# Gains sent with the key weights, the first split of x shared by two engines, and new orders of work

## The edit

The 32 columns of gains and nulls are no longer a load of their own: they are the tail of each row of the first key weights' load, and the load of the position network's input goes behind the first two loads of query weights. Of the four high parts of the first x, VectorE now makes two. The first keys and values are summed in `bank_p` instead of `bank_t`, whose x is still being read, so their high-by-high products no longer wait for the first low parts. The second filler is 8 transposes, not 17. GpSimd places its pads between the two first deviations. Behind the start the calls of all four engines are put in another order, with the same calls in all.

```diff
-        raw = sb("raw", [P, KC * QKV])
+        raw = sb("raw", [P, KC * QKV + COLUMNS])
...
-        cols_sb = sb("cols_sb", [P, COLUMNS])
+        cols_sb = raw[:, KC * QKV:KC * QKV + COLUMNS]
...
+        def keys_values_of(s):
+
+            return (bank_p if s == 0 else bank_t)[:, 0:2 * P]
...
+            def load_keys_and_columns():
+                sp.dma_start(raw[:, KC * INNER:KC * QKV + COLUMNS], keys_columns).then_inc(wkv_loaded[0], 16)
...
             load_x(0)
             load_x(1)
-            load_columns()
-            sp.dma_start(net_in_sb, net_in).then_inc(net_in_loaded, 16)
-            load_wkv(0)
+            load_keys_and_columns()
             load_wq(0, 0)
             load_wq(0, 1)
+            sp.dma_start(net_in_sb, net_in).then_inc(net_in_loaded, 16)
             load_bias0(0)
...
             constants()
             x_deviation(0)
+            pads()
             x_deviation(1)
             first_key_weights()
-            pads()
...
                 act.wait_ge(xt_psum, 2)
-                act.wait_ge(columns_loaded, 16)
-                for c in range(KC):
+                act.wait_ge(wkv_loaded[0], 16)
+                for c in range(KC // 2):
                     act.activation(xt_h[:, 0, c, :], first_x(c), ACT.Copy, scale=g_in_sb[:, 0, c:c + 1])\
                         .then_inc(xt_h_ready, 2)
...
             copy_keys(0)
             copy_queries(0, 1)
+            copy_queries(0, 2)
             copy_keys_values(0)
+            exps(0, 0)
             net_tanh(0, TP1, bank_o)
-            exps(0, 0)
-            copy_queries(0, 2)
             copy_queries(0, 3)
...
             def first_null():
 
-                dve.wait_ge(columns_loaded, 16)
+                dve.wait_ge(wkv_loaded[0], 16)
...
             def split_first_x():
 
+                dve.wait_ge(xt_psum, 2)
+                dve.wait_ge(wkv_loaded[0], 16)
+                for c in range(KC // 2, KC):
+                    dve.tensor_scalar(xt_h[:, 0, c, :], first_x(c), g_in_sb[:, 0, c:c + 1], None, ALU.mult).then_inc(xt_h_ready, 2)
+                dve.wait_ge(xt_h_ready, 2 * KC)
                 for c in range(KC):
-                    dve.wait_ge(xt_h_ready, KC * (1 + 2 * c // KC))
                     last = dve.scalar_tensor_tensor(out=xt_l[:, 0, c, :], in0=first_x(c), scalar=g_in_sb[:, 0, c:c + 1],
                                                     in1=xt_h[:, 0, c, :].bitcast(F32), op0=ALU.mult, op1=ALU.subtract)
...
             x_stats(0)
             x_stats(1)
-            halve_gains()
             first_null()
...
             take_mask(0)
-            null_key(0)
+            halve_gains()
             net_first()
             weights(0, 2)
+            null_key(0)
+            weights(0, 3)
             net_norm(RSTD1, bank_o[:, :])
-            weights(0, 3)
...
-                to = bank_t[:, 0:2 * P]
+                to = keys_values_of(0)
                 pe.wait_ge(w_h_ready, 1)
-                pe.wait_ge(xt_ready, 1)
                 pe.wait_ge(xt_h_ready, 2 * KC)
                 for c in range(KC):
                     pe.matmul(to, wh[c], xh[c], start=c == 0, stop=False)
+                pe.wait_ge(xt_ready, 1)
                 for c in range(KC // 2):
                     pe.matmul(to, wh[c], xl[c], start=False, stop=False)
...
             def transpose_p(n, g):
 
                 pe.wait_ge(p_ready[g], n + 1)
+                if n == 0 and g == 0:
+                    pe.wait_ge(kt_ready, 1)
+                    pe.wait_ge(kvt_copied, 1)
...
             idle(20)
             transpose_x(0)
             transpose_x(1)
-            idle(17)
+            idle(8)
             project_first_keys_values()
             net_positions()
...
             project_queries(0, 2, 0)
+            project_queries(0, 2, 1)
+            scores(0, 0)
             transpose_keys_values(0)
-            scores(0, 0)
+            project_queries(0, 3, 0)
             net_transposes(CEN1, bank_o)
-            project_queries(0, 2, 1)
-            project_queries(0, 3, 0)
             project_queries(0, 3, 1)
...
```

More of the change, by code:

```diff
@@ L121, in flat, with build @@
     return v.rearrange("(a n) -> a n", a=1)
-def build(nc, x, bias0, columns, rows, masks, wq, wkv, wo, g_out, net_in, w1, b1, w2, out):
+def build(nc, x, bias0, keys_columns, rows, masks, wq, wkv, wo, g_out, net_in, w1, b1, w2, out):
     table = nc.dram_tensor("bias_table", (H, HALF, TABLE_WIDTH), F32, kind="Internal").ap()
@@ L638, in _ @@
             masked_bias(1, 1)
+            masked_bias(1, 2)
+            normalise(0, 3)
+            normalise(1, 0)
+            masked_bias(1, 3)
             net_deviation(MV2, VE2)
[L640 to L643, removed]
             masked_bias(2, 0)
+            normalise(1, 1)
             masked_bias(2, 1)
-            normalise(1, 1)
             normalise(1, 2)
+            masked_bias(2, 2)
             normalise(1, 3)
-            masked_bias(2, 2)
+            normalise(2, 0)
             masked_bias(2, 3)
-            normalise(2, 0)
+            normalise(2, 1)
             masked_bias(3, 0)
-            masked_bias(3, 1)
-            normalise(2, 1)
             y_deviation(0)
             normalise(2, 2)
+            masked_bias(3, 1)
             normalise(2, 3)
@@ L672, in _ @@
             x_deviation(7)
+            masked_bias(4, 0)
             masked_bias(4, 1)
@@ L679, in _ @@
             masked_bias(4, 3)
+            normalise(4, 1)
+            query_norms(2, 1, 0)
             masked_bias(5, 0)
-            normalise(4, 1)
             normalise(4, 2)
             masked_bias(5, 1)
-            masked_bias(5, 2)
-            key_norms(3)
             query_norms(2, 1, 1)
             normalise(4, 3)
+            key_norms(3)
+            masked_bias(5, 2)
             masked_bias(5, 3)
@@ L696, in _ @@
             query_norms(3, 0, 1)
+            masked_bias(6, 3)
             normalise(5, 3)
+            y_deviation(4)
             normalise(6, 0)
-            masked_bias(6, 3)
-            masked_bias(7, 0)
             query_norms(3, 1, 0)
             normalise(6, 1)
+            masked_bias(7, 0)
             normalise(6, 2)
             masked_bias(7, 1)
+            normalise(6, 3)
+            query_norms(3, 1, 1)
             masked_bias(7, 2)
-            normalise(6, 3)
-            y_deviation(4)
-            query_norms(3, 1, 1)
             normalise(7, 0)
+            masked_bias(7, 3)
             normalise(7, 1)
-            masked_bias(7, 3)
-            y_deviation(5)
             normalise(7, 2)
             normalise(7, 3)
+            y_deviation(5)
             y_deviation(6)
@@ L817, in copy_keys @@
                     of = slice(0, DH) if layer_of_pair(s) == 0 else r
-                    last = act.activation(kt[r, :, half, 2:LOW], bank_t[of, 0:2 * P].rearrange("p (a t) -> p a t", a=2),
+                    last = act.activation(kt[r, :, half, 2:LOW], keys_values_of(s)[of, :].rearrange("p (a t) -> p a t", a=2),
                                           ACT.Copy, scale=DH ** -0.5 if layer_of_pair(s) == 0 else 1.0)
@@ L879, in _ @@
             split_x(3)
+            output_weights(0, 0)
             exps(0, 3)
-            output_weights(0, 0)
+            copy_p(0, 2)
+            exps(1, 0)
+            split_o(0, 0)
             output_weights(0, 2)
             copy_queries(1, 0)
-            copy_p(0, 2)
-            exps(1, 0)
             exps(1, 1)
-            split_o(0, 0)
-            copy_keys_values(1)
             copy_keys(1)
             copy_p(0, 3)
+            exps(1, 2)
+            weights(1, KEYS)
             net_tanh(1, TP2, bank_y)
-            exps(1, 2)
             copy_queries(1, 1)
+            exps(1, 3)
             copy_p(1, 0)
+            copy_keys_values(1)
+            output_weights(0, 4)
+            copy_p(1, 1)
+            split_o(0, 1)
+            exps(2, 0)
+            copy_p(1, 2)
             copy_queries(1, 2)
-            output_weights(0, 4)
-            weights(1, KEYS)
-            exps(1, 3)
+            copy_queries(1, 3)
             output_weights(0, 6)
-            split_o(0, 1)
-            copy_p(1, 1)
-            exps(2, 0)
+            copy_p(1, 3)
+            exps(2, 1)
+            split_o(1, 0)
             weights(1, 0)
[L904 to L908, removed]
+            copy_p(2, 0)
             exps(2, 2)
-            weights(1, 1)
-            copy_p(2, 0)
             exps(2, 3)
+            split_o(1, 1)
             copy_p(2, 1)
-            split_o(1, 1)
-            copy_p(2, 2)
             exps(3, 0)
             split_o(2, 0)
+            copy_p(2, 2)
+            weights(1, 1)
             copy_p(2, 3)
@@ L920, in _ @@
             split_o(2, 1)
+            split_x(4)
             copy_p(3, 0)
-            split_x(4)
+            exps(3, 2)
             copy_p(3, 1)
             split_x(5)
-            exps(3, 2)
+            exps(3, 3)
+            copy_p(3, 2)
             split_o(3, 0)
```

(225 more changed lines are left out.)

63 lines of the change are left out of this document (25 added, 38 removed).

## The computation

```python
x = x + _L0(x, fside, mask_BxS_bk0, ...)      # x: 32 x 128 x 512
x = x + _L1(x, mask_BxS_bf1, ...)
# each layer, with the causal and key masks:
xn = layernorm(x, g_in)
q, (k, v) = xn @ Wq, xn @ Wkv                 # 16 heads of 64; one key and value head; a null key and value ahead
# L1: q = l2norm(q) * q_scale, k = l2norm(k) * k_scale, scores * 8; L0: scores * 64 ** -0.5
p = softmax(q @ k.T + bias)                   # L0: given bias, L1: w0 -> ln, silu -> w1 -> ln, silu -> w2
out = layernorm((p @ v) @ Wo, g_out)
```

## Baseline

| what | before |
|---|---|
| time, median of 3 runs | 177.33 us |
| profiled execution's own time | 177.81 us |
| its span on the slowest core (core 1) | 176.0 us |
| spans of the 8 cores | 174.4 to 176.0 us |
| TensorE busy (fillers counted) | 167.2 us, 95% |
| VectorE, ScalarE, GpSimd busy | 127.0, 117.6, 104.5 us |
| TensorE's share of the chain that ended last | 89% |
| TensorE waiting for normalised x (two waits, longest 1.3 us) | 1.8 us |
| TensorE's scores waiting for copied queries (one wait) | 0.6 us |

### Profiler output for the unedited kernel

The page is one execution under the profiler, slowest core; times in us unless marked ns, Lnnn a source line. Parts: engine busy times, 40 slices in busy tenths (PEclk is TensorE's granted clock), DMA queues, the critical chain, the costliest instruction groups (busy, mean ns, idle before and its releaser), DMA issues.

```text
span 176.0 us, 4079 instructions; the slowest of 8 cores (174.4 to 176.0 us)
## 1 busy us (share of the span) xinstructions
PE 167.2 (95%) x1227; PEld 138.7 (79%) x1227; DVE 127.0 (72%) x461; ACT 117.6 (67%) x407; POOL 104.5 (59%) x188
## 2 busy tenths in 40 slices
PE   6799998999999999999999998999999999999980
PEld 6698997589979778777897895999967677677780
DVE  1568887979338589886793695569878997693474
ACT  3182665898799795854984186398999765978200
POOL 1527995666661975672235023795999989884011
PEclk9999999999999999999999999999999999999998
DMA  5999991000599836820000006000000000010111
GB/s 84 267 290 325 322 337 51 6 0 0 169 247 356 146 46 123 221 89 4 0 2 0 0 4 236 6 4 0 0 4 2 0 2 4 0 60 4 60 60 61
DMA packets 8137, 15.79 MB, mean 90 GB/s; under 512 B 1970, under 2 KB 4658, under 8 KB 7476
## 3 DMA queue, kind: packets, MB, share of 16 engines
q1 hardware_dynamic: 7972, 15.47, 30.5%
q10 hardware_dynamic: 144, 0.07, 0.1%
HBM read 13.70 MB, written 1.84 MB: 88 GB/s over the span
## 4 chain that ended last, share of the span: by engine, by line
PE 89%; DVE 5%; DMA 3%; issue 1%; DVEq 0%; ACT 0%; SPq 0%
PE bank_q L1519 23%; PE bank_y L1717 23%; PE bank_s L1672 9%; PE bank_p L1682 7%; PE bank_o L1701 5%; PE bank_o L1697 4%; PE bank_q L1730 3%; DMA x_all<-in_x 3%; PE bank_y L1519 3%; PE bank_t L1519 2%; PE bank_t L1565 2%; PE bank_p L1527 1%; PE bank_q L1598 1%; DVE x_moments_sb L1135 1%; DVE xt_l L1154 1%
## 5 line engine op out<-in xcount | busy, mean ns | idle before, releaser
L832 ACT ACTIVATE p_raw<-s_sb,neg_m 128x66 f32<-128x66 f32 (+1 forms) x128 | 46.6, 374 | 3.8 <-DVE neg_m L1248 3.4
L1519 PE MATMUL bank_q<-xt_h,wq_h 128*128 128x256 f32 x128 | 37.2, 291 | 0.0
L1519 PE MATMUL bank_q<-xt_h,wq_l 128*128 128x256 f32 x128 | 36.1, 282 | 0.0
L1519 PE MATMUL bank_q<-xt_l,wq_h 128*128 128x256 f32 x128 | 36.0, 281 | 0.0
L568 POOL TENSOR_TENSOR p_sb<-p_raw,rden 128x256 f32<-128x256 f32 x32 | 20.7, 648 | 19.7 <-DVE rden L1255 19.2
L559 POOL TENSOR_TENSOR bias_g<-bias,mask_row 128x260 f32<-128x260 f32 x32 | 22.4, 699 | 5.1 <-DVE neg_m L1239 3.6
L832 ACT ACTIVATION_READ_ACCUMULATOR p_raw<-s_sb,neg_m 128x1 f32 x128 | 25.2, 197 | 0.0
L1519 PEld LDWEIGHTS bank_q<-xt_h,wq_h 128*128 128x128 f32 x128 | 24.0, 188 | 0.8 <-issue 0.8
L1717 PE MATMUL bank_y<-wo_h,ot_h 128*128 128x512 f32 x56 | 24.4, 436 | 0.1
L1519 PEld LDWEIGHTS bank_q<-xt_l,wq_h 128*128 128x128 f32 x128 | 24.3, 190 | 0.0
L1519 PEld LDWEIGHTS bank_q<-xt_h,wq_l 128*128 128x128 f32 x128 | 24.0, 188 | 0.0
(11 more groups left out here) (148 smaller groups left out, 380.7 us busy)
## 6 DMA issues: line engine op xcount, KB each, us to landing
raw<-in_wq SPq DMA_DIRECT2D x8, 512.0 KB, 10.7
wo_raw<-in_wo SPq DMA_DIRECT2D x4, 1024.0 KB, 6.9
x_all<-in_x SPq DMA_DIRECT2D x4, 256.0 KB, 9.2
w_sb<-in_w SPq DMA_DIRECT2D x1, 1024.0 KB, 13.7
bias<-in_bias SPq DMA_DIRECT2D x2, 392.0 KB, 10.0
bias_table<-net SPq DMA_DIRECT2D x1, 768.0 KB, 11.3
out_x<-x_all SPq DMA_DIRECT2D x3, 256.0 KB, 2.0
raw<-in_wkv SPq DMA_DIRECT2D x2, 256.0 KB, 4.9
```

What stands on the lines that cost most here:

```text
L832: last = act.activation(p_raw[:, g % 2, lo:hi], s_sb[:, g % 2, lo:hi], ACT.Exp, bias=neg_m[:, h:h + 1], scale=-1.0 if layer_of(n) == 0 els ...
L1519: last = pe.matmul(to, a, b, start=(k == 0), stop=(k == len(passes) - 1))
```

## On the chip

The edit cost 1.0% of the run time.

The changed kernel takes 179.44 us (178.78 to 179.66, 4 runs) against 177.55 us of the kernel before, measured beside it (177.24 to 178.05, 4 runs): 1.0103 of it, interval 1.0067 to 1.0139. It is slower by 1%, where 176.4 us was forecast. Ratios leave out the executions in which the cores of a die ran longer at a lower clock, so they can differ a little from the quotient of two medians.

What follows compares the result with a forecast made beforehand. The prediction took TensorE to bound the kernel: 177.33 less 0.8 us at the start and 0.1 us net from the new orders gives about 176.4 us. It expected 175.5 to 177.5 us.

Steps and rivals of the forecast that it cites:

- the first low parts: At the start: VectorE starts them after its own share of high parts, ending near 12.0 us against 11.9 before.
- The step that failed: At the start: the merged load may hold the first null, and behind it the normalised x, for up to 0.2 us.
- priced the 8 fillers at 1.2 us: At the start: eight fillers at 2.59 / 17 us each would end near 10.5 us.
- The gain of 0.8 us at the start: Keys and values end 1.1 us sooner, near 12.2 instead of 13.30; the third query weights' limit leaves about 0.8 us.
- The shared split: At the start: with two of the four high parts on VectorE, all are there at about 10.2 us instead of 10.9.
- the low part of the third group of query weights: Next limit at the start: it ends at 19.35 us, while TensorE would ask for it at about 19.1.
- The 0.1 us net from the new orders: Behind the start: new orders may take some 0.3 us off the middle waits and add a little elsewhere.
- the two waits of TensorE in the middle: Mid-kernel: besides the start, the only place time can come from, about 1.1 us together.
- TensorE bounds the kernel: Whole kernel: TensorE is busy 167.2 of 176.0 us, and the chain of waits hardly leaves it between start and tail.
- the tail of about 5 us: Kernel end: some 5 us behind TensorE's last product stays.
- The way to the other side: New ScalarE and VectorE lists make TensorE wait at three or four new places, 0.6 us each: about 178.3 us; slower 0.12.

## Afterwards

### Why the prediction was wrong

The cause of the 1% is the merged load. The null column (`null_kn`, 128 numbers) is VectorE's first call that needs the columns, and it stands in VectorE's list ahead of the normalisation of x. Before, it waited for a small load of 16 KB; now it waits for that load and the 256 KB of key weights in one. With the columns as a load of their own again, and all else of the change kept, the kernel took 1.0010 of the time before; with the merge kept and that one call moved behind the normalisations, 0.9981; the changed kernel took 1.0103. Between the slowest cores of the two profiles the span grew by 1.4 us, 0.9 us of it ahead of the first query product and 0.4 us behind it.

**The step that failed** is the sentence that the merged load may hold the first null, and behind it the normalised x, for up to 0.2 us. It held VectorE for 2.3 us on the slowest core and 1.8 us on core 0. On core 0 the normalisation moved from 5.52 to 7.13 us; between the slowest cores of the two profiles it moved from 6.70 to 7.69 us. The forecast gave no source for the 0.2 us. They fit the slowest core of the kernel before, whose second x landed so late (VectorE took it up at 5.65 us) that the key weights came right behind it: its normalisation began at 6.70 us, and the key weights released ScalarE at 6.88 us. On core 0 of that profile the cost could have been read (start us, us, engine, line, operation):

```profile
5.35 0.14 DVE L1027 TENSOR_SCALAR null_kn<-cols_sb 128x1 f32<-128x1 f32 x1
5.52 1.00 DVE L1146 TENSOR_SCALAR xn<-x_all,x_mean_var,x_rstd 128x512 f32<-128x512 f32 x2
...
7.37 0.63 ACT L739 ACTIVATE wq_h<-raw 128x512 fp32r<-128x512 f32 x1 [5.15 <-DMA raw<-in_wkv]
```

The columns had served VectorE at 5.35 us, and the key weights released ScalarE at 7.37 us: a call that goes from the first load to the second moves by about 2 us. The Trainium skill says, on the page "PSUM — Partial Sum Buffer", section "Engine vs sequencer instructions", that VectorE's queue is strictly first in, first out. The trace agrees: x's moments were ready, and both normalisations stood behind the waiting null column.

**What the late x then cost** was not in the prediction at all: TensorE's clock. TensorE stood 0.9 to 2.6 us between its fillers and the transposes of x. On three of the 8 profiled cores the 8 fillers behind them took 1.54 to 1.91 us instead of 1.04, and the query products of the slowest core began at 15.21 instead of 14.28 us. One of the three had full speed and was then granted 0.50 (1.2 GHz) from 9.6 to 13.0 us; on the two others full speed is on record only from 10.4 and 13.7 us on, so the 20 fillers had not brought their clock up. The length of the wait alone does not decide it: one core was slow after 1.53 us, another at full speed after 1.69. The prediction had priced the 8 fillers at 1.2 us from the 17 of before on the slowest core; these ran partly at the low clock themselves (2.80 us, against 2.02 us on six other cores), and that went unread. With 10 more fillers ahead of x, and x as late as in the changed kernel, all cores kept full speed and the kernel took 0.9998 of the time before: this shows that the loss is paid in the clock. With an early x and 10 fillers fewer the clock was low at first on all 8 cores and the kernel took only 1.0020: it takes the late x and the low clock together. The Trainium skill, on the page "TensorE: Matmul & The Clock Gate", section "HAM oscillation — how this bites in real kernels", says that a wait for a DMA between stretches of matmuls can send the clock back to its low level. Core 6 of the changed kernel agrees, with 0.50 granted from 9.6 us on after TensorE had stood 2.58 us for VectorE, which waited for the merged load.

**The gain of 0.8 us at the start** was mis-sized too, apart from the merge. The shared split did what was said: the four high parts took 0.9 us instead of 1.6. With the 1 us by which x came later taken off, the first low parts (done at 12.93 us on the slowest core, forecast about 12.0) and the low part of the third group of query weights (20.13 us, forecast 19.35) were also about where they were put. But with the columns apart the kernel took 1.0010 (0.9974 to 1.0047) of the time before, and with the null column moved 0.9981 (0.9945 to 1.0016), neither a change that can be told from none. With the columns apart, the first query product of the slowest core in the profile came 1.0 us sooner than before (13.29 instead of 14.28 us), but that core then needed 162.5 us to the end, against 161.7 on the slowest core before. On cores where x is early a second chain sets the pace: with the null column moved, a core that began its queries at 11.72 us reached the second scores at 27.10 us, no sooner than a core of the kernel before that began them at 12.39 us (26.98 us). That chain came from the second load of query weights, through VectorE's low part and GpSimd's list to the first probabilities. The prediction had followed the slowest core alone, where x was the limit.

**The 0.1 us net from the new orders** came out with the other sign: from the first query product to the end the changed kernel takes 162.3 us instead of 161.9. Of the two waits of TensorE in the middle, the one of the scores fell from 0.6 to 0.2 us and the one for the normalised x (0.5 us) is gone, but a wait of 0.7 us ahead of the query norms is new. That part was read from profiles and not run by itself; with the old orders and the rest of the change, that stretch took 162.0 us, but the kernel as a whole 1.0123 of the time before, so bringing the old orders back does not take the loss away. That kernel has another cost of its own at the start, the two normalisations of x beside GpSimd's low part (2.06 to 2.19 us instead of 1.00), so it does not price the orders alone.

**What was right**: TensorE bounds the kernel (167.6 of 177.4 us busy), the tail of about 5 us stays, and the start weighs more than the rest. The way to the other side that was named, three or four new waits of TensorE of 0.6 us through the new lists, is not what happened.

### What to carry to other kernels

A small load that many calls wait for is worth its own place ahead of a large one: before merging the two, look in every engine's list for the first call that needs the small one, and for what stands behind it. The Trainium skill, on the page "DMA: Bandwidth & Descriptors", section "Rules for kernel authors", advises to coalesce many small transfers into one large one; here one 16 KB load less cost 1%, because its data landed later for the call that stood first in VectorE's list. Where the slowest of several cores sets the time, read a start on more than the slowest core of one profile, and give TensorE enough fillers ahead of its first real input: with 20 and a late x, three of 8 cores ran part of the start at the low clock, with 30 none.

### What the runs showed of the hardware

The normalisation of x on VectorE and GpSimd's low part of the key weights disturb each other, and which one pays depends on which begins first, here a matter of less than 0.1 us. Where the second normalisation had begun when GpSimd's subtraction started (changed kernel, all 8 cores), the two normalisations took 1.00 us and the subtraction 1.55 us instead of 1.27. With the merge alone, where one more call of 0.1 to 0.2 us stood ahead of them on VectorE, the subtraction took 1.27 us and the two normalisations 2.18 us. With the null column moved, core 7 shows it on a single call:

```profile
6.27 0.55 DVE L1147 TENSOR_SCALAR xn<-x_all,x_mean_var,x_rstd 128x512 f32<-128x512 f32 x1
...
7.20 1.26 POOL L600 TENSOR_TENSOR wq_l<-raw,wq_h 128x512 fp32r<-128x512 f32 x1
...
7.26 1.48 DVE L1147 TENSOR_SCALAR xn<-x_all,x_mean_var,x_rstd 128x512 f32<-128x512 f32 x1 [0.45 <-POOL x_rstd L580]
```

The same normalisation took 0.55 us alone and 1.48 us when it began 0.06 us behind GpSimd's call.
